# The decay of a selective scan in two PSUM banks in place of SBUF

**Trace summary.** The page is one execution under the profiler, slowest core; times in us unless marked ns, Lnnn a source line. Parts: engine busy times, 40 slices in busy tenths (PEclk is TensorE's granted clock), DMA queues, the critical chain, the costliest instruction groups (busy, mean ns, idle before and its releaser), DMA issues. The chain is left out here.

```text
span 653.1 us, 5898 instructions
## 1 busy us (share of the span) xinstructions
PE 455.4 (70%) x1770; PEld 165.0 (25%) x1780; DVE 521.3 (80%) x506; ACT 280.5 (43%) x431; POOL 182.8 (28%) x98
## 2 busy tenths in 40 slices
PE   4857475556546778989978665576454568889886
PEld 1312111101101244333733211111110123443335
DVE  5899999999996567755278999999999946667534
ACT  3764422223212633764648433223223135356573
POOL 4035265445443200000000544544445411000010
PEclk9988787787758879999988687875676778799999
DMA  5000000000000000001000000000000000000000
GB/s 207 0 1 1 1 0 1 1 0 1 0 0 1 2 0 2 2 0 34 4 32 1 1 1 0 0 1 0 0 1 0 1 1 1 1 1 2 1 33 32
DMA packets 1763, 5.89 MB, mean 9 GB/s; under 512 B 320, under 2 KB 320, under 8 KB 1600
## 3 DMA queue, kind: packets, MB, share of 16 engines
q1 hardware_dynamic: 1728, 5.47, 2.3%
HBM read 4.42 MB, written 1.05 MB: 8 GB/s over the span
## 5 line engine op out<-in xcount | busy, mean ns | idle before, releaser
L304 POOL TENSOR_TENSOR hc_sb<-state_sb,crep_sb 128x1024 f32<-128x1024 f32 x64 | 153.3, 2397 | 164.2 <-DVE state_sb L746 140.2
L435 ACT ACTIVATE decay_sb<-ps,nega_sb 128x512 f32<-128x512 f32 x128 | 84.9, 687 | 181.7 <-DVE state_sb L746 150.8
L1071 PE MATMUL ps<-hc_sb,c_sb 128*32 128x512 f32 x256 | 89.5, 793 | 99.0 <-POOL hc_sb L304 87.1
L746 DVE TENSOR_TENSOR_SCAN state_sb<-decay_sb,drive_sb 128x512 f32<-128x512 f32 x64 | 113.2, 1805 | 0.0
L746 DVE TENSOR_TENSOR_SCAN state_sb<-decay_sb,state_sb,drive_sb 128x512 f32<-128x512 f32 x64 | 105.6, 1686 | 0.0
L712 DVE TENSOR_TENSOR drive_sb<-ps,brep_sb 128x1024 f32<-128x1024 f32 x64 | 78.0, 1222 | 2.5
L803 DVE TENSOR_REDUCE negmax_sb<-ps 128x1 f32<-128x128 f32 (+7 forms) x64 | 45.9, 753 | 20.8 <-PE ps L1103 20.5
L999 PE MATMUL ps<-delta_sb,c_sb 128*128 128x512 f32 x64 | 47.3, 880 | 15.0 <-ACT decay_sb L435 11.3
L493 ACT ACTIVATE brep_sb<-ps 128x512 f32<-128x512 f32 (+3 forms) x96 | 41.4, 494 | 32.7 <-PE ps L1140 29.5
L1071 PEld LDWEIGHTS ps<-hc_sb,c_sb 128*32 128x32 f32 x256 | 11.0, 123 | 169.1 <-POOL hc_sb L304 133.9
L315 POOL TENSOR_TENSOR delta_sb<-delta_sb,b_sb 128x512 f32<-128x512 f32 x4 | 4.2, 1038 | 167.2 <-DVE delta_sb L875 167.2
(11 more groups left out here) (158 smaller groups left out, 693.7 us busy)
## 6 DMA issues: line engine op xcount, KB each, us to landing
x_sb<-x SPq DMA_DIRECT2D x3, 512.0 KB, 3.5
w_sb<-wts SPq DMA_DIRECT2D x1, 1365.0 KB, 8.7
out<-decay_sb SPq DMA_DIRECT2D x4, 256.0 KB, 2.2
c_sb<-cst SPq DMA_DIRECT2D x1, 593.0 KB, 5.6
decay_sb<-convw SPq DMA_DIRECT2D x1, 512.0 KB, 6.9
w_sb<-wts SPq DMA_DIRECT2D x1, 314.5 KB, 5.9
b_sb<-b SPq DMA_DIRECT2D x1, 0.5 KB, 6.2
```

The costliest lines, as they stand in the source:

```text
L304: nc.gpsimd.tensor_tensor(hc_sb[:, slot:slot + 2, :], state_sb[:, st:st + 2, :], twice(crep_sb[:, c, ng, :]), ALU.mult).then_inc(S["hc_rea ...
L435: nc.scalar.activation(decay_sb[:, i % NDEC, :], bank(s), ACT.Exp, scale=nega_sb[:, col:col + 1]).then_inc(S["decay_ready"], 1)
L746: nc.vector.tensor_tensor_scan(state_sb[:, i % NST, :], decay_sb[:, i % NDEC, :], drive_sb[:, i % NDRV, :], first, ALU.mult, ALU.add).then ...
L1071: mm(bank(4 + c, rows=slice(32 * j, 32 * j + 32)), C("sum"), hc_sb[:, i % NHC, :], start=(ng == 0), stop=(ng == NG - 1)).then_inc(S["hc_su ...
```

**Timings so far.**

| | before |
|---|---|
| time, median of three runs | 650.24 us (649.87 to 651.97) |
| profiled execution, span | 653.1 us |
| VectorE busy | 521.3 us (80%) |
| TensorE busy | 455.4 us (70%) |
| ScalarE busy | 280.5 us (43%) |
| GpSimd busy | 182.8 us (28%) |
| the 128 scans | 218.8 us |
| the 64 drive multiplies | 78.0 us |
| GpSimd's 64 multiplies by C | 153.3 us |

**Computes.**

```python
def selective_scan(x, delta, A, Bp, Cp, D_skip):
    def step(h, inp):
        x_t, d_t, B_t, C_t = inp
        dA = jnp.exp(d_t[:, :, None] * A)                       # decay
        h = dA * h + d_t[:, :, None] * B_t[:, None, :] * x_t[:, :, None]   # drive
        y_t = jnp.sum(h * C_t[:, None, :], axis=-1)
        return (h, y_t)
...
h = mamba_block(x, ...)          # in_proj, conv, silu, x_proj, softplus, selective_scan, gate, out_proj
x = _layernorm(x + attention_block(h, ...))
x = _layernorm(x + ffn(x))
```

**Modification.** The decays of scans 8 to 63 of each turn go to PSUM, to bank 6 for even and bank 7 for odd scans, and are read there by the scan; those of scans 0 to 7 stay in SBUF. A decay in PSUM is written once the scan two before it is done; in SBUF it was the scan six before. Du keeps banks 2 and 3 alone: its spread for the next group of eight scans waits until the last drive of the present group has been written; before, that spread went to the other pair of banks, eight scans earlier. The output projection waits for 32 drives in place of 28, and a gate and a tanh of z move forward by a few places.

```diff
-        DU_BANK = [2, 6]
+        DU_BANK, DECAY_BANK, DECAY_IN_SBUF = 2, 6, 8
...
+        def decay_at(i):
+
+            return decay_sb[:, i % NDEC, :] if i < DECAY_IN_SBUF else bank(DECAY_BANK + i % 2)
...
-                    if i >= NDEC:
+                    if DECAY_IN_SBUF > i >= NDEC:
                         act.wait_ge(S["state_ready"], count("state_ready", i - NDEC + 1))
+                    if i >= DECAY_IN_SBUF + 2:
+                        act.wait_ge(S["state_ready"], count("state_ready", i - 1))
                     col = (2 * pr + s) * NG + ng
-                    nc.scalar.activation(decay_sb[:, i % NDEC, :], bank(s), ACT.Exp,
+                    nc.scalar.activation(decay_at(i), bank(s), ACT.Exp,
                                          scale=nega_sb[:, col:col + 1]).then_inc(S["decay_ready"], 1)
...
+                    if i == 12:
+                        tanh_z(7)
                     if i == 16:
-                        tanh_z(7)
                         act.preload_act_table_set(LN_EXP)
...
-                    nc.vector.tensor_tensor(drive_sb[:, slot:slot + 2, :], banks(DU_BANK[k // 4 % 2], 2),
+                    nc.vector.tensor_tensor(drive_sb[:, slot:slot + 2, :], banks(DU_BANK, 2),
...
-                    nc.vector.tensor_tensor_scan(state_sb[:, i % NST, :], decay_sb[:, i % NDEC, :],
+                    nc.vector.tensor_tensor_scan(state_sb[:, i % NST, :], decay_at(i),
                                                  drive_sb[:, i % NDRV, :], first,
                                                  ALU.mult, ALU.add).then_inc(S["state_ready"], 1)
-                    if i in (2, 9, 14):
-                        gate_z(5 + (2, 9, 14).index(i))
+                    if i in (2, 9, 13):
+                        gate_z(5 + (2, 9, 13).index(i))
...
                 def out_proj(c):
                     if c == 0:
                         pe.wait_ge(setup_pool, 3)
-                        pe.wait_ge(S["drive_ready"], count("drive_ready", 28))
+                        pe.wait_ge(S["drive_ready"], count("drive_ready", 32))
...
-                spread(0, DU_BANK[0], du_sb, "durep_ready")
+                spread(0, DU_BANK, du_sb, "durep_ready")
...
-                pe.wait_ge(S["du1_ready"], count("du1_ready", 1))
-                pe.wait_ge(S["crep1_stored"], count("crep1_stored", 2))
-                spread(1, DU_BANK[1], du_sb, "durep_ready")
                 for i in range(64):
...
                     if i == 0:
+                        pe.wait_ge(S["du1_ready"], count("du1_ready", 1))
                         pe.wait_ge(S["decay_ready"], count("decay_ready", 8))
                         spread(1, 0, delta_sb, "drep_ready")
...
-                    if i % 8 == 4 and q < 7:
+                    if i % 8 == 4 and q < 8:
                         pe.wait_ge(S["drive_ready"], count("drive_ready", 4 * q))
-                        spread(q + 1, DU_BANK[(q + 1) % 2], du_sb, "durep_ready")
+                        spread(q, DU_BANK, du_sb, "durep_ready")
                     if i % 8 == 0 and 1 < q < 8:
                         pe.wait_ge(S["decay_ready"], count("decay_ready", 8 * q))
                         spread(q, 0, delta_sb, "drep_ready")
```

**Outcome.** New time over old: 1.070, so slower.

| | before | after |
|---|---|---|
| time, median of four runs each | 651.11 us (649.87 to 653.26) | 697.75 us (696.46 to 700.98) |
| ratio after to before | | 1.070 (95% interval 1.066 to 1.075) |
| profiled execution, span | 653.1 us | 695.6 us |
| VectorE busy | 521.3 us | 456.5 us |
| VectorE idle ahead of the drive multiply | 2.5 us | 110.3 us |

The change makes the kernel 7% slower. VectorE does 64.8 us less work (521.3 less 456.5), most of it in the scans, and stands about 108 us longer in front of the drive multiply.

What follows compares the result with a forecast made beforehand. VectorE was taken to set the pace in the scan stage: 650 us, less 66 for unblocked scans and hidden gating, plus 117 for new boundary and end waits, gave 701; predicted 700, range 674 to 722, slower 0.93.

Steps and rivals of the forecast that it cites:

- the whole chain: Scan stage, group boundaries: VectorE stands for exponential, delta spread, four sums and du spread, 9.0 us each.
- The gain: Scans from scan 8 on: with decay in PSUM they run beside GpSimd, 0.96 us a pair, 54 us.
- The per-pair term: Two scans beside GpSimd: 3.38 us falls to twice the median 1.21, giving back 0.96 us a pair.
- The gating: Gating of y falls into VectorE's new wait at group boundaries, giving about 12 us more.
- The wait: VectorE's drive at six boundaries in each batch: 0.69, 3.78, about 2.5 and 1.98, 9.0 us each, 108 in all.
- The prediction's alternative with all links at the faster pace: TensorE's sums and spreads all at the faster pace: a boundary costs about 6.6 us, the time is about 672.
- the predicted gain of 66: Scan stage: 54 us from scans unblocked beside GpSimd and about 12 from gating of y inside the new wait.
- 108 and 7: Waits before VectorE's drive: 108 us at six boundaries per batch; the boundary ahead of them about 3.5 us each.
- The 2 us put down for the end of the stage: End of the scan stage: the output projection waits for the last drive, 1 us in each batch.
- The strongest other side: TensorE's order leaves du spread before VectorE asks for it; only the unblocked scans' gain remains, 590 us.

**Why the prediction was right.**

**The main cause.** The kernel became 7% slower (697.75 us against 651.11) because VectorE stands idle at every boundary between groups of eight scans: 108.9 us in 14 places, none of which it had before. With the decay written only two scans ahead, the last decay of a group comes late; TensorE, working in program order, waits for it, and only then spreads delta, does four sums, and spreads du; and with one pair of banks for du, VectorE's next drive multiply cannot start before. The runs separate the parts. Each is an edit of the changed kernel. At ten of the boundaries the du spread was moved ahead of the delta spread, with two of the sums ahead of both: the ten waits fell from 84.4 to 5.2 us and the time to 622.6 us, 4.6% below the kernel before. With all decays in SBUF, one pair of du banks and the same order, a lead of six scans took 661.9 us and a lead of two 741.6. So the loss is neither PSUM nor the short lead in itself: it is the short lead together with an order that hangs du behind it. No run keeps both pairs of du banks with the short lead, so how much of the 80 us between those two runs needs the single pair is open.

**Ready work behind the wait.** The prediction let VectorE stand for the whole chain. In this program that is right, but only because the next group's drive is issued ahead of the present group's last two scans. At the boundary at 100 us these two were ready from 101.01 us on and ran at 110.74, for 2.33 us. Issued first, they would fit into the wait: by an estimate from these 2.33 us, up to 33 us over 14 boundaries. No run tried it.

**The gain, right in kind and somewhat larger than forecast.** The prediction said that a scan with its decay in PSUM would run beside GpSimd, worth 0.96 us a pair over 56 pairs, 54 us. The 112 scans that moved to PSUM took 191.9 us before and 134.2 after, 57.7 us less, 1.03 a pair. Another 3.4 us came without PSUM: the last pair of each turn's first group still reads SBUF, but now runs behind the new wait while GpSimd rests, in 2.33 us where it took 3.65 and 4.44. Together the scans gave 61.2 us. Beside GpSimd's multiply, most pairs took 3.4 to 3.5 us before, and every pair from PSUM 2.33 to 2.45 after. With only the place of the decay put back to SBUF, the waits stayed (109.4 us) and the scans took 200.3 us in place of 157.6. That is what the Trainium skill's page "SBUF — State Buffer" says under "Who interferes with whom": a VectorE instruction with two SBUF inputs contends with a GpSimd instruction that reads SBUF, one with at most one, outside the two-port performance modes, does not; these pairs agree. The per-pair term was low because it took twice the median 1.21 from 3.38, but two free scans in a row take 2.33, since the second starts before the first has ended.

**The gating, right.** Gating y is two VectorE operations, the second of which, with both inputs in SBUF, took 2.30 us beside GpSimd: 3.0 us for both. Four of these gatings, two a turn, were expected to fall into the new wait and to be worth 12 us. They do lie there (0.72 and 0.69 us, then 8.05 us of idleness). That gives 6.5 us as shorter operations, and the 5.6 us that they still take are spent inside the wait: 12.1 us.

**The wait, right link by link.** Predicted were 0.69 for the exponential, 3.78 for delta, 2.5 for four sums and 1.98 for du, 9.0 us. The boundary at 100 us measured 0.66, 3.78, 2.87 and 1.98, and 9.28 of idleness. The twelve heavy boundaries hold 100.2 us of idleness, 8.4 each; with the gatings of y and of z that VectorE runs inside them (7.0 us in all) that is 8.9 each. The two boundaries ahead of them waited 5.08 and 3.55 us against 3.5 predicted for each. With the four sums moved behind the du spread the waits fell from 108.9 to 79.6 us and the time to 666.4, which shows that this link is paid in full.

**The clock.** From 101 to 110 us, a boundary, the granted clock is 0.68 of full speed. The delta spread is at the lower level: TensorE had been idle 6.86 us, and its four matmuls took 3.78 us, while the four of du, after TensorE had worked since 101.07 us, took 1.98. The Trainium skill's page "TensorE: Matmul & The Clock Gate" says under "What's actually happening" that the gate gives the array 1.2 or 2.4 GHz; the ratio of these two, 1.9, is near that. The boundaries are not alike: at 148 us, after the same 6.86 us of idleness, delta took 3.41, the four sums 1.91 and du 1.98 us, with a granted clock of 0.81 from 148 to 156 us. The prediction's alternative with all links at the faster pace, 6.6 us a boundary and 672 us, did not come about: the mean of 8.9 us is near the slow case. The scan stage as a whole is granted less: 0.66 from 44 to 220 us, against 0.75 before from 44 to 214, with TensorE busy 88.5 us in place of 99.6.

**The sum.** VectorE's busy time fell by 64.8 us and its idleness ahead of the drive grew by 107.8 (110.3 less 2.5): 43.0 us, against 42.5 between the two profiled spans. That 64.8 lies so near the predicted gain of 66 is in part chance, because the two count different things: the 66 is 54 for the scans and 12 for gatings hidden whole, and the 64.8 is 61.2 for the scans and 6.5 for the gatings, less some 3 us of small changes elsewhere. In the prediction's own terms the waits, with the gates inside them, were 107.3 and 8.6 us against 108 and 7; the gatings gave 12 against 12; and the scans 61 against 54. The last is the term that was off, and it is most of why the forecast added 51 us where the medians differ by 46.6 and the profiled spans by 42.5. The 2 us put down for the end of the stage were not isolated by any run. The strongest other side, that du would be spread before VectorE asks for it (590 us), did not hold in the order that the change has. In the order that makes it so at ten of the fourteen boundaries the kernel took 622.6 us, with 24.0 us of waits left at the other four.

**What to carry to other kernels.**

When a buffer is cut from six slots to two, look not only at its producer and consumer but at whatever waits on the producer's count: here a spread on an engine that works in program order, and everything behind that spread in the same program. Walk once around the loop for the boundary, not the steady state: the links behind the late event add up, and moving the one that is needed first to the front was worth more (75 us) than all that the scans gained (61 us). Look also at what the waiting engine holds back: an instruction that waits blocks the ready ones behind it. Here a VectorE scan that met GpSimd with both inputs in SBUF was freed by putting one input in PSUM (3.4 to 2.3 us a pair); the price was the banks, and it is paid in the schedule.

**What the runs showed of the hardware that was not expected.**

A scan of 128x512 costs the same with its decay in PSUM as in SBUF, if it does not meet GpSimd: median 1205 ns against 1208, and 1264 against 1264 with a carried state (the latter from the run with all decays in SBUF and a lead of six). ScalarE's exponential was a little shorter into PSUM than into SBUF: 662 ns mean against 687, in 112 instructions after and 128 before. The Trainium skill's page "ScalarE: Activation LUTs" says under "Step-by-step: what each stage is for" that ScalarE writes PSUM faster than SBUF; these rows agree, by 4%.
